# Graph attention and mixture of experts on one core: neighbour indices kept in each node's record instead of fetched block by block

## The chip, the cores and the metric

The kernel runs on one core of one Trainium2 chip. The metric is the device time of one launch in microseconds (us). The engines are TensorE (PE), VectorE (DVE), ScalarE (ACT), GpSimd (POOL) and SyncE (SP). SP, ACT and POOL also issue DMAs; indirect ones, whose row numbers are read from a tile, are issued by POOL alone.

## The reference, cut to what matters

The input is `x` (6250 nodes, 256 features) and 206250 edges `src -> dst`, sorted by `dst`. The first layer is graph attention, the second a mixture of 16 experts, of which each node uses two.

```python
h = jnp.einsum('nf,fhd->nhd', layernorm(x), W)          # 8 heads of 32
a_src = jnp.sum(h * att_src, axis=-1)
a_dst = jnp.sum(h * att_dst, axis=-1)
e = jax.nn.leaky_relu(a_src[src] + a_dst[dst], 0.2)
alpha = softmax of e over the edges of each dst
out = segment_sum(h[src] * alpha[:, :, None], dst) + bias
x = x + relu(out)
x = x + moe(layernorm(x))                               # top 2 of 16 experts, then a layernorm
```

So each node needs the rows `h[src]` of all its edges. Since the edges are sorted by `dst`, the numbers of a node's neighbours stand side by side in `src`, from the node's start on.

## The kernel before

There are three stages, each a block of five instruction streams with a barrier behind it.

**`build_graph`** normalises `x` and projects it to `table`, whose row is `h` and `a_src` of a node (264 words). Beside that it finds for each node where its edges start: POOL gathers 49 pieces of `dst` (L334), DVE counts in them (L415) and writes `start` (L420). DVE and PE then sort the nodes by degree: DVE makes the class table (L435) and a running count over it (L438), PE and DVE find each node's place (L454), and DVE writes the places of seven blocks at a time to `position_i` (L458). POOL waits for them and scatters one record per node to DRAM in the order of degree, in 49 indirect DMAs (L343). A record is `RROW` words: `x`, `a_dst`, start, degree and node number.

**`attend`** walks over the 49 blocks of 128 nodes, largest degree first. A block has as many slots as its largest degree, and up to 64 slots (`W`) are one window. SP loads the records of block b into `recb` (L734), but only once DVE has finished block b - 2 (`after(sp, y_ready, b - 1)`; `y_ready` comes with L984). POOL has a program of its own: for each slot one indirect DMA fetches a table row for each of the 128 nodes (L815), by the column `nbr[:, p, s]` of neighbour numbers; slots that a block does not have are jumped over. The numbers themselves come by another indirect DMA, `fetch_nbrs` (L780, L783, L784), which POOL issues for the next block between the fourth and the fifth slot of this one. At the head of each block POOL also works out `win_next` (L810). DVE waits for a block's rows, does the softmax (L919 to L945), weighs the rows (L950) and closes the block (L957 to L984); PE adds up the rows (L1067).

**`experts`** runs the experts and the last layernorm. Ahead of it POOL dispatches the first part of the nodes (L843).

```python
sp.dma_start(recb[:, p, :], records[bass.ds(b * P, P), :])          # L734
nc.gpsimd.indirect_dma_start(rows[p][:, s, :], None, table[:, :],   # L815
    bass.IndirectOffsetOnAxis(ap=nbr[:, p, s:s + 1], axis=0))
```

Of the kernel before, what the change touches and what calls it, by code (L numbers as in the profile page):

```python
# [13 lines left out]
P = 128  # L14
# [10 lines left out]

TROW = D + H
WCOL = D + 2 * H
RROW = D + H + 4
C_ADST, C_START, C_DEG, C_ID = D, D + H, D + H + 1, D + H + 2

SEG = 454
NSEG = E // SEG
# [3 lines left out]
W = 64  # L36
GW = W // GS
EDGE_PAD = SEG + W
NEG = -1.0e30
MASK = -2.0e30  # L40

# [102 lines left out]
def build_graph(nc, outer, g):  # L144
# [9 lines left out]
    with ExitStack() as ctx:  # L154
# [33 lines left out]
        full_seg = sb("full_seg", [P, NB])  # L188
        seg_at = sb("seg_at", [P, NB], I32)
        seg_row = spare(SRING * SEG).bitcast(I32).rearrange("p (r s) -> p r s", r=SRING)  # L190
        junk = spare(2 * SEG).rearrange("p (b s) -> p b s", b=2)
        in_seg = sb("in_seg", [P, NB])
        start = sb("start", [P, NB + 1])
        deg = sb("deg", [P, NB])
# [42 lines left out]
        adst_ready = sem("adst_ready")  # L237
        h_stored = [sem(f"h_stored{j}") for j in range(B1)]
        start_ready = sem("start_ready")
        end_spread = sem("end_spread")  # L240
        classes_ready = sem("classes_ready")
        counted = sem("counted")
# [55 lines left out]
        def _(pool):  # L298
# [32 lines left out]
            for t in range(NB):  # L331
                if t >= SRING:
# [2 lines left out]
                                             bass.IndirectOffsetOnAxis(ap=seg_at[:, t:t + 1], axis=0)  # L335
                                             ).then_inc(seg_gathered[t % SRING], 16)

            pool.wait_ge(adst_ready, NB)
            for k in range(NB // B1):
                pool.wait_ge(position_ready, k + 1)  # L340
                for j in range(B1):
                    t = k * B1 + j
                    nc.gpsimd.indirect_dma_start(records[:, :], bass.IndirectOffsetOnAxis(ap=position_i[:, t:t + 1], axis=0),  # L343
                                                 rec[:, t, :], None).then_inc(records_stored, 16)
# [3 lines left out]
        def _(dve):  # L348
# [57 lines left out]
            def normalise(k):  # L406
                for j in range(B1):
# [12 lines left out]
            nc.vector.scalar_tensor_tensor(out=start[:, 0:NB], in0=full_seg[:], scalar=float(SEG), in1=in_seg[:],  # L420
                                           op0=ALU.mult, op1=ALU.add).then_inc(start_ready, 1)
            dve.wait_ge(start_ready, 1)
            dve.wait_ge(end_spread, 1)
            own.do(nc.vector.tensor_tensor(deg[:], ps_small[:, 0:NB], start[:, 0:NB], ALU.subtract))
            own.settle()
# [144 lines left out]
def attend(nc, outer, g):  # L570
# [10 lines left out]
    MOST_BEFORE = E // GS + 2 * NB  # L581
    MOST_SLOTS = E + 2 * NB
    SLOTS_AFTER = PART + 1
    POOL_STEPS = 3
    WINDOW_STEPS = 14
    BLOCK_STEPS = 10
    GATE_STEPS = 15
# [1 line left out]
    with ExitStack() as ctx:  # L589
        def sb(name, shape, dt=F32):  # L590
            return ctx.enter_context(nc.sbuf_tensor(name, shape, dt))

        def sem(name):
            return ctx.enter_context(nc.semaphore(name))
# [1 line left out]
        rows = [arena[:, i * W * TROW:(i + 1) * W * TROW].rearrange("p (s r) -> p s r", r=TROW) for i in range(2)]  # L596
        recb = sb("recb", [P, 2, RROW])
        zeros = sb("zeros", [P, D])
        starts = sb("starts", [P, NB], I32)
        win_at = sb("win_at", [P, 2], I32)  # L600
        win_was = sb("win_was", [P, 2], I32)
        win_next = sb("win_next", [P, 2], I32)
        shift = sb("shift", [P, 2], I32)
        nbr = sb("nbr", [P, 2, W], I32)
        logit = sb("logit", [P, W, H])
        mask = sb("mask", [P, W])
        left = sb("left", [P, 1])
# [41 lines left out]
        cleared = [sem(f"cleared{p}") for p in range(2)]  # L649
        pool_filled = sem("pool_filled")  # L650
        own_pool = [sem(f"own_pool{p}") for p in range(2)]
        starts_loaded = sem("starts_loaded")
        rec_loaded = [sem(f"rec_loaded{p}") for p in range(2)]
        nbr_loaded = [sem(f"nbr_loaded{p}") for p in range(2)]
        rows_gathered = [sem(f"rows_gathered{p}") for p in range(2)]
# [43 lines left out]
        def windows_for(eng, slots):  # L699
            return eng.snap((slots + (W - 1)) >> (W.bit_length() - 1), min_val=1, max_val=MOST_WINDOWS)  # L700
# [11 lines left out]
        def slots_before_of(eng, b):  # L712
            return before(eng, 3, b, MOST_SLOTS)
# [7 lines left out]

        @block.sync
        def _(sp):
            with nc.allow_non_contiguous_dma(reason="one word of each record"):
                sp.dma_start(starts[:].unsqueeze(2), records[:, C_START:C_START + 1].bitcast(I32).rearrange("(b p) o -> p b o", p=P)
                             ).then_inc(starts_loaded, 16)
            sp.dma_start(bias_b[:], bias.rearrange("(o d) -> o d", o=1).partition_broadcast(P)).then_inc(consts, 16)
            sp.dma_start(gate_bb[:], gate_b.rearrange("(o d) -> o d", o=1).partition_broadcast(P)).then_inc(consts, 16)
            sp.dma_start(gate_sb[:], gate_w.rearrange("(c p) x -> p c x", p=P)).then_inc(consts, 16)
# [19 lines left out]
            sp.wait_ge(pool_filled, 4)  # L749
# [22 lines left out]

        @block.gpsimd
        def _(pool):
            def fetch_nbrs(p, steps, b):


                at = win_next[:, p:p + 1] if b is None else starts[:, bass.ds(b, 1)]
                steps.settle()
                steps.do(nc.gpsimd.tensor_tensor(win_at[:, p:p + 1], at, shift[:, 0:1], ALU.add))  # L780
                steps.settle()

                steps.do(nc.gpsimd.tensor_tensor(win_was[:, p:p + 1], win_at[:, p:p + 1], shift[:, 0:1], ALU.add))  # L783
                nc.gpsimd.indirect_dma_start(nbr[:, p, :], None, src_pad[:, :],  # L784
                                             bass.IndirectOffsetOnAxis(ap=win_at[:, p:p + 1], axis=0),
                                             bounds_check=E, oob_is_err=False).then_inc(nbr_loaded[p], 16)

            pool.wait_ge(blk_steps, 2)
            nc.gpsimd.memset(shift[:, 0:1], 0).then_inc(pool_filled, 1)
            nc.gpsimd.memset(shift[:, 1:2], W).then_inc(pool_filled, 1)  # L790
            nc.gpsimd.memset(nbr[:, :, :], 0).then_inc(pool_filled, 1)
            nc.gpsimd.memset(zeros[:], 0.0).then_inc(pool_filled, 1)
            pool.wait_ge(pool_filled, 4)
            pool.wait_ge(starts_loaded, 16)
            fetch_nbrs(0, Steps(pool, own_pool[0]), 0)

            def gather(b, p, k):
                slots = slots_of(pool, b)
                windows_before, slots_before = windows_before_of(pool, b), slots_before_of(pool, b)
                windows = windows_for(pool, slots)  # L800
                with nc.gpsimd.Fori(0, windows) as w:
                    with nc.gpsimd.If(w > 0):

                        pool.wait_ge(rows_gathered[p], (w * W + slots_before) * 16)
                        fetch_nbrs(p, Steps(pool, own_pool[p], (w + windows_before) * POOL_STEPS), None)
                    pool.wait_ge(nbr_loaded[p], (w + windows_before + 1) * 16)

                    pool.wait_ge(summed[p], w + windows_before + 1)

                    nc.gpsimd.tensor_tensor(win_next[:, p:p + 1], win_at[:, p:p + 1], shift[:, 1:2], ALU.add  # L810
                                            ).then_inc(own_pool[p], 1)
                    rest = pool.snap(slots - w * W)

                    def slot(s):
                        nc.gpsimd.indirect_dma_start(rows[p][:, s, :], None, table[:, :],  # L815
                                                     bass.IndirectOffsetOnAxis(ap=nbr[:, p, s:s + 1], axis=0)
                                                     ).then_inc(rows_gathered[p], 16)

                    slot(0)
                    for s in range(1, W):  # L820
                        if s == GS and not (isinstance(b, int) and b == NB - 1):

                            with nc.gpsimd.If(w < 1):
                                q = 1 - p
                                if isinstance(b, int) and b == 0:
                                    fetch_nbrs(q, Steps(pool, own_pool[q]), 1)
                                else:
                                    slots_q = slots_before_of(pool, b + 1)
                                    windows_q = windows_before_of(pool, b + 1)

                                    pool.wait_ge(rows_gathered[q], slots_q * 16)
                                    fetch_nbrs(q, Steps(pool, own_pool[q], windows_q * POOL_STEPS), b + 1)
                        with nc.gpsimd.If(rest > s):
                            slot(s)

            alternating(nc.gpsimd, NB, gather)

            pool.wait_ge(part_slots, 1)
            pool.wait_ge(rows_cleared, (MOST_0 + CLEAR - 1) // CLEAR + 2)
            for b in range(PART):  # L840
                pool.wait_ge(y_loaded[b % YRING], 16 * (b // YRING + 1))
# [751 lines left out]
```

## Time and profile before

| | |
|---|---|
| median of 3 runs | 3108.47 us (3104.52 to 3111.43) |
| the profiled execution | 3105.57 us, of which the span from first to last instruction is 3103.7 us |
| busy in the span | POOL 65%, PE 49%, DVE 46%, ACT 19% |
| gathers of table rows (L815) | 1643, 1583.1 us busy |
| fetches of neighbour numbers (L784) | 49, 51.3 us busy |

Times in the rows below are in us from the start of the span unless marked ns. A row of the timeline reads: start, duration, engine, line, operation, output <- input, and in brackets how long the engine stood idle before it and what ended that. Engines with a q behind the name (SPq) are the engine's own sequence of DMA issues.

### The profile page before, as it was taken

To read this page: it belongs to the slowest core of one execution; us is meant where nothing else is said; L and a number is where in the kernel's file an instruction comes from. 1 tells how busy PE (TensorE), PEld (TensorE's weight loads), DVE (VectorE), ACT (ScalarE), POOL (GpSimd) and SP (SyncE) were. 2 spreads that over 40 slices of the span, in tenths; PEclk is the share of its full clock that TensorE was granted. 3 is DMA by queue.
4 is the path that set the end of the run, shared out by engine and by line. 5 is a ranking of instruction groups with operands and counts; after the bars stand their busy time and mean duration, and the time that the engine had idled before them with its cause. 6 is when DMAs were issued, how large, how long until landed. Compare 5 with 4: busy or idle time off the path is not lost. (4 is left out here: it accounts for less than half of the span.)

```text
span 3103.7 us, 40728 instructions
## 1 busy us (share of the span) xinstructions
PE 1514.1 (49%) x5619; PEld 924.5 (30%) x5620; DVE 1417.1 (46%) x3886; ACT 593.1 (19%) x1424; POOL 2032.9 (65%) x2230
## 2 busy tenths in 40 slices
PE   1750353443443434443544344444444328999970
PEld 1540121121221211211222112122222117998870
DVE  8730353535354543554454555555555520113625
ACT  0400001010101101101110111111111115666752
POOL 2466777777777777777777777777777744003716
PEclk9855676676766766766766666766676659999995
DMA  5524444444444444444444444444444475224624
GB/s 157 186 87 113 117 116 132 114 132 116 132 114 132 114 129 132 115 128 128 131 115 129 128 129 128 129 129 128 126 128 130 155 255 211 71 69 142 218 93 142
DMA packets 224461, 409.87 MB, mean 132 GB/s; under 512 B 49663, under 2 KB 141865, under 8 KB 224262
## 3 DMA queue, kind: packets, MB, share of 16 engines
q0 software_dynamic: 98640, 276.64, 31.4%
q1 hardware_dynamic: 96564, 101.08, 10.1%
q10 hardware_dynamic: 29216, 31.73, 2.9%
q14 instruction: 31, 0.25, 0.0%
q8 instruction: 10, 0.16, 0.0%
HBM read 316.78 MB, written 94.17 MB: 132 GB/s over the span
## 5 line engine op out<-in xcount | busy, mean ns | idle before, releaser
L815 POOL DMA_INDIRECT arena<-table,nbr x1643 | 1583.1, 964 | 494.3 <-issue 494.0
L1067 PE MATMUL bank<-arena,ident 128*128 (+1 forms) x1712 | 854.0, 663 | 989.3 <-DVE arena L950 989.3
L1067 PEld LDWEIGHTS bank<-arena,ident 128*128 128x128 f32 x1712 | 362.0, 215 | 1446.3 <-DVE arena L950 994.8
L950 DVE TENSOR_TENSOR arena<-arena,bank x428 | 488.4, 1213 | 8.2 <-issue 8.2
L1347 POOL DMA_INDIRECT taken<-queue_out,slot x98 | 97.7, 997 | 312.4 <-DVEq L1464 220.7
L919 DVE TENSOR_TENSOR logit<-arena,recb 128x512 f32<-128x512 f32 x49 | 33.9, 693 | 514.1 <-DMA arena<-table,nbr 513.1
L1555 PE MATMUL bank<-xT,w_now 128*128 128x128 f32 x1824 | 230.7, 281 | 16.1 <-ACT xT L1501 16.1
L1555 PEld LDWEIGHTS bank<-xT,w_now 128*128 128x128 f32 x1824 | 219.1, 197 | 18.2 <-ACT xT L1501 16.4
L1565 PE MATMUL bank<-arena,hT 128*128 x912 | 219.5, 384 | 4.6 <-DVE rows_out L1421 4.6
L1421 DVE TENSOR_TENSOR rows_out<-bank,b_b 128x256 f32<-128x256 f32 x114 | 48.4, 424 | 346.5 <-DMA queue_out<-rows_out 315.5
L1565 PEld LDWEIGHTS bank<-arena,hT 128*128 128x128 f32 x912 | 167.3, 194 | 23.8 <-issue 5.2
L957 DVE TENSOR_TENSOR acc<-acc,bank 128x256 f32<-128x256 f32 x49 | 20.6, 421 | 319.5 <-PEq L1078 319.5
L1040 PE MATMUL bank<-ident,xy_out 128*128 128x128 f32 x98 | 33.7, 447 | 272.0 <-DVE xy_out L984 271.9
L1497 ACT COPY w_now<-arena 128x1024 f32 x114 | 119.2, 1046 | 188.3 <-issue 110.4
L1016 ACT ACTIVATE fade<-drop 128x8 f32<-128x8 f32 x49 | 10.2, 208 | 726.4 <-DVE logit L933 726.4
L1508 ACT ACTIVATE hT<-bank,b_cols 128x128 f32<-128x128 f32 x456 | 130.5, 369 | 41.7 <-PE bank L1555 37.6
L1022 ACT ACTIVATE square<-xy_out,neg_mean 128x256 f32<-128x256 f32 x49 | 24.9, 508 | 582.0 <-DVE ids L978 582.0
L1007 ACT ACTIVATE ratio<-gap 128x1 f32<-128x1 f32 x49 | 9.9, 203 | 573.1 <-DVE gap L869 573.1
L1040 PEld LDWEIGHTS bank<-ident,xy_out 128*128 128x128 f32 x98 | 14.2, 204 | 277.1 <-DVE xy_out L984 277.1
L334 POOL DMA_INDIRECT arena<-dst_pad,seg_at x49 | 47.2, 963 | 69.3 <-DVE seg_at L372 40.7
L1016 ACT ACT_TABLE_LOAD x49 | 62.9, 1283 | 151.3 <-PEq L154 103.1
L343 POOL DMA_INDIRECT records<-arena,position_i x49 | 47.7, 973 | 54.9 <-DVE position_i L458 40.3
(237 smaller groups left out, 1910.2 us busy)
## 6 DMA issues: line engine op xcount, KB each, us to landing
arena<-table,nbr POOLq DMA_INDIRECT x1643
queue_in<-zeros SPq DMA_DIRECT2D x49, 384.0 KB, 3.6
arena<-in_L_ffn_w_dram ACTq DMA_DIRECT2D x32, 512.0 KB, 10.9
rows_in<-queue_in SPq DMA_DIRECT2D x114, 128.0 KB
queue_out<-rows_out ACTq DMA_DIRECT2D x114, 128.0 KB
queue_out<-zeros SPq DMA_DIRECT2D x49, 256.0 KB, 4.0
xy<-xy_out SPq DMA_DIRECT2D x49, 256.0 KB, 4.0
xy_in<-xy SPq DMA_DIRECT2D x49, 256.0 KB, 2.8
```

What stands on the lines that cost most here:

```text
L343: nc.gpsimd.indirect_dma_start(records[:, :], bass.IndirectOffsetOnAxis(ap=position_i[:, t:t + 1], axis=0), rec[:, t, :], None).then_inc(r ...
L815: nc.gpsimd.indirect_dma_start(rows[p][:, s, :], None, table[:, :], bass.IndirectOffsetOnAxis(ap=nbr[:, p, s:s + 1], axis=0)).then_inc(row ...
L950: nc.vector.tensor_tensor(slots, slots, prob[:, bass.ds(i * GS, GS), :].unsqueeze(3).to_broadcast([P, GS, H, HD]), ALU.mult).then_inc(weig ...
L1016: nc.scalar.activation(fade[:], drop[:], ACT.Exp).then_inc(probs_ready[p], 1)
L1040: last = nc.tensor.transpose(ps_y[:, c * P:(c + 1) * P], xy_out[:, p, D + c * P:D + (c + 1) * P], ident[:])
L1067: last = nc.tensor.matmul(ps_sum[p][:, :].rearrange("p (s d) -> p s d", s=2), ident[:], rows[p][:, bass.ds(i * GS + c, 2), 0:D], start=(st ...
L1347: nc.gpsimd.indirect_dma_start(taken[:, b % RING, c, :], None, queue_out[:, :], bass.IndirectOffsetOnAxis(ap=slot[:, c, b:b + 1], axis=0)) ...
L1421: nc.vector.tensor_tensor(rows_out[:, p, :], ps_down[p][:, 0:D], b2_b[:, bass.ds(e, 1), :].rearrange("p o d -> p (o d)"), ALU.add).then_in ...
L1497: nc.scalar.copy(w1_now[:, p, :, :], w1_sb[:, bass.ds(e, 1), :, :].rearrange("p o c f -> p (o c) f")).then_inc(w1_ready, 1)
L1508: last = nc.scalar.activation(hT[:, 1 - p, c, :], ps_up[1 - p][:, c * P:(c + 1) * P], ACT.Relu, bias=b1_cols[:, bass.ds(e * FC + c, 1)])
L1555: last = nc.tensor.matmul(ps_up[1 - p][:, f * P:(f + 1) * P], w1_now[:, 1 - p, c, f * P:(f + 1) * P], xT[:, 1 - p, c, :], start=(c == 0), ...
L1565: last = nc.tensor.matmul(ps_down[p][:, 0:D], hT[:, p, c, :], w2_sb[:, bass.ds(e, 1), c, :].rearrange("p o d -> p (o d)"), start=(c == 0), ...
```

## The change

The record grows by 64 words, which hold the node's first 64 neighbour numbers. `build_graph` fetches them: DVE copies the starts to an integer tile `start_i`, POOL fetches 64 numbers for each node in 49 more indirect DMAs into the record tile `rec`, and waits until all have landed before it scatters the first record. In `attend` the gathers read the numbers from `recb`. POOL therefore waits for SP's load of the records (`rec_loaded`) at the head of each block. `fetch_nbrs`, the tiles `nbr`, `starts`, `win_at`, `win_was`, `win_next`, the load of `starts` and the work of L780, L783, L784 and L810 are gone; only a block with over 64 slots fetches again, in `next_nbrs`.

```diff
+RROW = D + H + 4 + W
+C_ADST, C_START, C_DEG, C_ID, C_NBR = D, D + H, D + H + 1, D + H + 2, D + H + 4
...
+            pool.wait_ge(start_ready, 2)
+            for t in range(NB):
+                nc.gpsimd.indirect_dma_start(rec[:, t, C_NBR:C_NBR + W].bitcast(I32), None, src_pad[:, :],
+                                             bass.IndirectOffsetOnAxis(ap=start_i[:, t:t + 1], axis=0)
+                                             ).then_inc(nbr_fetched, 16)
+
             pool.wait_ge(adst_ready, NB)
+            pool.wait_ge(nbr_fetched, 16 * NB)
             for k in range(NB // B1):
                 pool.wait_ge(position_ready, k + 1)
...
             dve.wait_ge(start_ready, 1)
+            nc.vector.tensor_copy(start_i[:], start[:, 0:NB]).then_inc(start_ready, 1)
...
-            with nc.allow_non_contiguous_dma(reason="one word of each record"):
-                sp.dma_start(starts[:].unsqueeze(2), records[:, C_START:C_START + 1].bitcast(I32).rearrange("(b p) o -> p b o", p=P)
-                             ).then_inc(starts_loaded, 16)
...
             def gather(b, p, k):
...
+                pool.wait_ge(rec_loaded[p], 16 * (k + 1))
+                nc.gpsimd.sem_inc(pool_filled, 1)
                 with nc.gpsimd.Fori(0, windows) as w:
                     with nc.gpsimd.If(w > 0):
 
                         pool.wait_ge(rows_gathered[p], (w * W + slots_before) * 16)
-                        fetch_nbrs(p, Steps(pool, own_pool[p], (w + windows_before) * POOL_STEPS), None)
-                    pool.wait_ge(nbr_loaded[p], (w + windows_before + 1) * 16)
+                        next_nbrs(p, pool.snap((w + windows_before - k) & 4095, min_val=0, max_val=4095))
 
                     pool.wait_ge(summed[p], w + windows_before + 1)
-
-                    nc.gpsimd.tensor_tensor(win_next[:, p:p + 1], win_at[:, p:p + 1], shift[:, 1:2], ALU.add
-                                            ).then_inc(own_pool[p], 1)
...
-                                                     bass.IndirectOffsetOnAxis(ap=nbr[:, p, s:s + 1], axis=0)
+                                                     bass.IndirectOffsetOnAxis(ap=recb[:, p, C_NBR + s:C_NBR + s + 1].bitcast(I32), axis=0)
...
-                        if s == GS and not (isinstance(b, int) and b == NB - 1):
...
-                                    pool.wait_ge(rows_gathered[q], slots_q * 16)
-                                    fetch_nbrs(q, Steps(pool, own_pool[q], windows_q * POOL_STEPS), b + 1)
```

**Place one** is POOL's program in `build_graph`, from the last gathers of `dst` pieces to the first record scatters. Before:

```order
L334 DMA arena<-dst_pad,seg_at 128x454 [waits seg_counted] x42
L343 DMA records<-arena,position_i 6272x268 [waits position_ready,adst_ready]
L343 DMA records<-arena,position_i 6272x268 x6
L343 DMA records<-arena,position_i 6272x268 [waits position_ready]
L343 DMA records<-arena,position_i 6272x268 x6
```

And now, where `arena<-src_pad,start_i` are the fetches of neighbour numbers:

```order
L337 DMA arena<-dst_pad,seg_at 128x454 [waits seg_counted] x42
L343 DMA arena<-src_pad,start_i 128x64 [waits start_ready]
L343 DMA arena<-src_pad,start_i 128x64 x48
L353 DMA records<-arena,position_i 6272x332 [waits position_ready,nbr_fetched,adst_ready]
L353 DMA records<-arena,position_i 6272x332 x6
L353 DMA records<-arena,position_i 6272x332 [waits position_ready]
```

The 49 fetches stand between the two groups, and the first scatter has one wait more.

**Place two** is POOL's program in `attend` from the head of block 1 to its first gather of table rows. Before:

```order
L801 UNCONDITIONAL_BRANCH
L802 COMPARE_AND_BRANCH
L804 ISA
L78 REGISTER_ALU [waits rows_gathered1]
L780 TENSOR_TENSOR win_at<-win_next,shift 128x1 [waits own_pool1]
L78 REGISTER_ALU
L783 TENSOR_TENSOR win_was<-win_at,shift 128x1 [waits own_pool1]
L784 DMA nbr<-src_pad,win_at 128x64
L802 UNCONDITIONAL_BRANCH
L806 ISA
L810 TENSOR_TENSOR win_next<-win_at,shift 128x1 [waits summed1,nbr_loaded1]
L815 DMA arena<-table,nbr 128x264
```

And now (the rows from L802 to L790 are jumped over in a block's first window):

```order
L799 UNCONDITIONAL_BRANCH [waits rec_loaded1]
L800 COMPARE_AND_BRANCH
L802 ISA
L784 TENSOR_TENSOR recb<-recb,shift 128x1 [waits rows_gathered1]
L785 REGISTER_ALU
L787 DMA recb<-src_pad,recb 128x64 [waits own_pool1]
L790 REGISTER_ALU
L800 UNCONDITIONAL_BRANCH [waits nbr_loaded1]
L805 REGISTER_ALU
L810 DMA arena<-table,recb 128x264 [waits summed1]
```

The head of a block now waits for the records, and the addition of L810 is gone from ahead of the first gather.

**Place three** is the same program between the fourth slot and the fifth, from the last register loads to the fifth gather. Before:

```order
L691 TENSOR_LOAD plan
L691 ISA x2
L831 REGISTER_ALU
L78 REGISTER_ALU [waits rows_gathered0]
L780 TENSOR_TENSOR win_at<-starts,shift 128x1 [waits own_pool0]
L78 REGISTER_ALU
L783 TENSOR_TENSOR win_was<-win_at,shift 128x1 [waits own_pool0]
L784 DMA nbr<-src_pad,win_at 128x64
L823 UNCONDITIONAL_BRANCH
L833 COMPARE_AND_BRANCH
L815 DMA arena<-table,nbr 128x264
```

And now:

```order
L810 DMA arena<-table,recb 128x264
L816 UNCONDITIONAL_BRANCH
L816 COMPARE_AND_BRANCH
L810 DMA arena<-table,recb 128x264
L816 UNCONDITIONAL_BRANCH
```

Everything between the two gathers is gone, and the fifth follows the fourth as any other.

## Rows read from the trace of the kernel before

**Rows 1.** Windows by stage; busy us per engine, the attention's gather loop

```profile
core 0: us, PE busy (x) PEld busy (x) DVE busy (x) ACT busy (x) POOL busy (x), PEclk, DMA share, GB/s
243.00:2433.00 2190.00, 938.81 (x2065) 422.82 (x2065) 1058.72 (x2810) 224.56 (x428) 1674.41 (x1836) 0.68 0.44 125
```

**Rows 2.** Groups by line on POOL: busy us, mean ns, idle before

```profile
L815 POOL DMA_INDIRECT arena<-table,nbr x1643 | 1583.1, 964 | 494.3 <-issue 494.0 <-DMA arena<-table,nbr 0.3
L784 POOL DMA_INDIRECT nbr<-src_pad,win_at x49 | 51.3, 1047 | 16.1 <-issue 16.1
```

**Rows 3.** Timeline, POOL and DVE, head of block 7

```profile
654.04 0.95 POOL L815 DMA_INDIRECT arena<-table,nbr  x1 [0.30 <-issue]
...
655.36 0.96 POOL L815 DMA_INDIRECT arena<-table,nbr  x1 [0.15 <-issue]
...
657.75 0.69 DVE L923 SCALAR_TENSOR_TENSOR logit<-logit 128x512 f32<-128x512 f32 x1
657.88 1.39 POOL L815 DMA_INDIRECT arena<-table,nbr  x1 [0.30 <-issue]
...
659.57 0.95 POOL L815 DMA_INDIRECT arena<-table,nbr  x1 [0.30 <-issue]
...
660.59 0.70 DVE L933 TENSOR_TENSOR logit<-logit,top_new 128x512 f32<-128x512 f32 x1
660.82 0.52 POOL L783 TENSOR_TENSOR win_was<-win_at,shift 128x1 int32<-128x1 int32 x1
...
662.74 0.42 DVE L942 TENSOR_TENSOR acc<-acc,fade 128x256 f32<-128x256 f32 x1
662.88 1.10 POOL L815 DMA_INDIRECT arena<-table,nbr  x1 [0.30 <-issue]
```

**Rows 4.** Timeline of the graph build, DVE and POOL

```profile
124.71 0.21 DVE L420 SCALAR_TENSOR_TENSOR start<-full_seg,in_seg 128x49 f32<-128x49 f32 x1
...
131.80 6.69 DVE L435 TENSOR_TENSOR arena<-iota_key,key 128x6272 bf16<-128x6272 f32 x1
138.53 13.22 DVE L438 TENSOR_TENSOR_SCAN arena<-arena 128x6272 bf16<-128x6272 bf16 x1
...
159.82 0.17 DVE L458 CAST position_i<-position 128x7 int32<-128x7 f32 x1
...
160.84 1.01 POOL L343 DMA_INDIRECT records<-arena,position_i  x1 [40.27 <-DVE position_i L458]
...
222.16 0.97 POOL L343 DMA_INDIRECT records<-arena,position_i  x1 [0.30 <-issue]
```

**Rows 5.** Timeline of the attention's start, SP's issues and POOL

```profile
233.12 0.40 SPq L725 DMA_DIRECT2D starts<-records  x1
...
233.57 3.15 SPq L727 DMA_DIRECT2D bias_b<-in_L_gnn_bias_dram  x1
...
237.71 0.47 SPq L734 DMA_DIRECT2D recb<-records  x1
...
239.58 1.06 POOL L784 DMA_INDIRECT nbr<-src_pad,win_at  x1 [0.57 <-issue]
...
243.47 0.97 POOL L815 DMA_INDIRECT arena<-table,nbr  x1 [0.15 <-issue]
```

**Rows 6.** Line L784, issue to landing of its DMAs

```profile
DMA to landing us min/median/max: 2.3/2.5/3.5
```

**Rows 7.** Timeline, SP's record loads and POOL's first gathers, blocks 20 and 48

```profile
1272.90 0.34 SPq L734 DMA_DIRECT2D recb<-records  x1
...
1284.46 0.96 POOL L815 DMA_INDIRECT arena<-table,nbr  x1 [0.15 <-issue]
...
2403.72 0.35 SPq L734 DMA_DIRECT2D recb<-records  x1
...
2405.13 0.96 POOL L815 DMA_INDIRECT arena<-table,nbr  x1 [0.15 <-issue]
```

More of the change, by code:

```diff
@@ L27 @@
 WCOL = D + 2 * H
-RROW = D + H + 4
-C_ADST, C_START, C_DEG, C_ID = D, D + H, D + H + 1, D + H + 2
 SEG = 454
@@ L190, in build_graph @@
         seg_row = spare(SRING * SEG).bitcast(I32).rearrange("p (r s) -> p r s", r=SRING)
-        junk = spare(2 * SEG).rearrange("p (b s) -> p b s", b=2)
+        junk = sb("junk", [P, 2, SEG])
+        start_i = sb("start_i", [P, NB], I32)
         in_seg = sb("in_seg", [P, NB])
@@ L239, in build_graph @@
         start_ready = sem("start_ready")
+        nbr_fetched = sem("nbr_fetched")
         end_spread = sem("end_spread")
@@ L583, in attend @@
     SLOTS_AFTER = PART + 1
-    POOL_STEPS = 3
     WINDOW_STEPS = 14
@@ L598, in attend @@
         zeros = sb("zeros", [P, D])
[L599 to L604, printed above, removed]
+        shift = sb("shift", [P, 1], I32)
         logit = sb("logit", [P, W, H])
@@ L651, in attend @@
         own_pool = [sem(f"own_pool{p}") for p in range(2)]
-        starts_loaded = sem("starts_loaded")
         rec_loaded = [sem(f"rec_loaded{p}") for p in range(2)]
@@ L747, in load @@
                     sp.dma_start(xy[bass.ds(b * P - 2 * P, P), :], xy_out[:, p, :]).then_inc(xy_stored[p], 16)
-            sp.wait_ge(pool_filled, 4)
+            sp.wait_ge(pool_filled, 2)
             alternating(sp, NB, load)
@@ L774, in _, with next_nbrs @@
         def _(pool):
[L775 to L785, printed above, removed]
-                                             bounds_check=E, oob_is_err=False).then_inc(nbr_loaded[p], 16)
[L788 to L795, printed above, removed]
+            pool.wait_ge(blk_steps, 2)
+            nc.gpsimd.memset(shift[:], W).then_inc(pool_filled, 1)
+            nc.gpsimd.memset(zeros[:], 0.0).then_inc(pool_filled, 1)
+            pool.wait_ge(pool_filled, 2)
+            def next_nbrs(p, later):
+                at = recb[:, p, C_START:C_START + 1].bitcast(I32)
+                nc.gpsimd.tensor_tensor(at, at, shift[:], ALU.add).then_inc(own_pool[p], 1)
+                pool.wait_ge(own_pool[p], later)
+                nc.gpsimd.sem_inc(pool_filled, 1)
+                nc.gpsimd.indirect_dma_start(recb[:, p, C_NBR:C_NBR + W].bitcast(I32), None, src_pad[:, :],
+                                             bass.IndirectOffsetOnAxis(ap=at, axis=0),
+                                             bounds_check=E, oob_is_err=False).then_inc(nbr_loaded[p], 16)
+                pool.wait_ge(nbr_loaded[p], later * 16)
+                nc.gpsimd.sem_inc(pool_filled, 1)
             def gather(b, p, k):
@@ L800, in gather @@
                 windows = windows_for(pool, slots)
+                pool.wait_ge(rec_loaded[p], 16 * (k + 1))
+                nc.gpsimd.sem_inc(pool_filled, 1)
                 with nc.gpsimd.Fori(0, windows) as w:
@@ L804, in gather @@
                         pool.wait_ge(rows_gathered[p], (w * W + slots_before) * 16)
-                        fetch_nbrs(p, Steps(pool, own_pool[p], (w + windows_before) * POOL_STEPS), None)
-                    pool.wait_ge(nbr_loaded[p], (w + windows_before + 1) * 16)
+                        next_nbrs(p, pool.snap((w + windows_before - k) & 4095, min_val=0, max_val=4095))
                     pool.wait_ge(summed[p], w + windows_before + 1)
-                    nc.gpsimd.tensor_tensor(win_next[:, p:p + 1], win_at[:, p:p + 1], shift[:, 1:2], ALU.add
-                                            ).then_inc(own_pool[p], 1)
+                    nc.gpsimd.sem_inc(pool_filled, 1)
                     rest = pool.snap(slots - w * W)
@@ L820, in gather @@
                     for s in range(1, W):
-                        if s == GS and not (isinstance(b, int) and b == NB - 1):
[L823 to L829, printed above, removed]
-                                    pool.wait_ge(rows_gathered[q], slots_q * 16)
-                                    fetch_nbrs(q, Steps(pool, own_pool[q], windows_q * POOL_STEPS), b + 1)
                         with nc.gpsimd.If(rest > s):
```

## The prediction

> **What bounds the kernel now.** I read the windows by stage first, then the groups by line on POOL, then the timeline at three places. The gather loop is 2190 us of the span of 3103.7 us, and POOL is busy in 1674 us of it, more than any other engine [rows 1]. The rest is no wait: the 1643 gathers have 494 us of idle time before them, and all but 0.3 us of it is "issue", 0.30 us before each [rows 2]. So the loop is a string of DMA instructions on POOL, 0.95 + 0.30 = 1.25 us each, and what is added or taken away between two of them moves the end. The graph build is unlike that: POOL's first record scatter, at 160.84, came after 40.27 us of idle time, and from it POOL issued 49 scatters back to back, until 223.13 [rows 4].
>
> **The gather loop, what is removed.** At block 7 the fourth gather ends at 660.52 and the fifth starts at 662.88; 0.30 us of that gap is ordinary, so the fetch costs 2.06 us [rows 3]. The addition at the head (L810) opens a gap of 0.37 us between the end of one gather at 654.99 and the next at 655.36, where 0.30 would be: 0.07 us. That is 2.13 us in each of 48 blocks, 102 us. There are 49 fetches for 49 blocks [rows 2], so no block has over 64 slots, and the new code for a second window never runs.
>
> **Not all of it comes back.** One gather took 1.39 us and one 1.10, where 0.95 is usual, and L783 took 0.52 us [rows 3]. Each began while DVE ran an instruction with two inputs in SBUF (L923, L942, L933), and the gathers ended 0.82 us after that instruction: 657.75 + 0.69 + 0.82 = 659.26 against 659.27, and 662.74 + 0.42 + 0.82 = 663.98, which is what was measured. So such a DVE instruction holds back a POOL instruction that wants to read its index. Now I lay the new gathers on DVE's old times, which hang on the landing of the last row. They start at 655.29, 656.54, 657.79, and 0.04 us after L923's start the third is held until 658.44 and ends at 659.26, a stall of 0.52 us. The fourth ends at 660.51; the fifth, at 660.81, falls into L933 and ends at 661.29 + 0.82 = 662.11, a stall of 0.35 us. The sixth, at 662.41, is through before L942. That is 0.87 us of stalls where before, outside L783, there were 0.44 + 0.15 = 0.59. So a block gains 2.13 - 0.28 = 1.85 us, and 48 blocks 89 us.
>
> **The new wait at the head of a block.** POOL now needs the records of block b, which SP asks for when DVE has closed block b - 2. At block 20 SP issued them at 1272.90 and the first gather was at 1284.46, 11.6 us later; at block 48 only 1.4 us lie between [rows 7]. A small DMA lands 2.5 us after its issue [rows 6]; with a little for the larger record I take 3. So the wait costs nothing in most blocks and about 1.5 us in each of the last two or three: 3 us. Behind it on POOL wait all gathers of the block, and behind these DVE. The loop gains 89 - 3 = **86 us**.
>
> **The start of the attention.** Before, POOL waited for the load of the starts, did two additions, fetched (239.58) and gathered first at 243.47 [rows 5]. SP's issue of `bias_b` took 3.15 us just behind that load of 6272 single words; the issues before and after take 0.40 and 0.47. Without it SP can issue the records at about 235, and the first gather follows some 3 us later, near 238.5. If the issue of 3.15 us stays, it is 241. I take a gain of **5 us** (2 to 6).
>
> **The graph build, what is added.** The starts are written at 124.92 [rows 4]. The copy to integers takes 0.2 us like its kind, and POOL wakes 0.85 us after its releaser (159.99 to 160.84), so the first fetch is at 126.0. No fetch of this size stands in the stage; its nearest row is the gather of a table row, 1.25 us a piece. 49 of them undisturbed would have the last start at 126.0 + 48 x 1.25 = 186. The first scatter waits for its landing; a fetch at 239.58 let the next gather go at 243.47 after one addition, so I take 3.5 us and get 189.5, which is **29 us** later than 160.84. That is the lower bound.
>
> But DVE runs L435 from 131.80 to 138.49 and L438 from there to 151.75, both with two inputs in SBUF. By the stalls above, five fetches (126.0 to 131.0) get through before; the sixth is held until 138.49 and ends at 139.3; the seventh starts at 139.6, is held by L438 and ends at 151.75 + 0.82 = 152.57. The other 42 follow from 152.87, the last at 152.87 + 41 x 1.25 = 204.1, and the first scatter is at 207.6, **47 us** late. Nothing hides this: the scatters are as many as before, POOL issues them one after the other, and the attention waits behind them. Their pace should stay, since the time of such an instruction doesn't follow the row's size in the rows of L343 and L815 (0.97 us and 0.95). Holds longer than 0.7 us are not shown by this trace, so both bounds are kept; I take the upper, since the same kind of DVE instruction held POOL in each of the three cases above. The Trainium skill (SBUF — State Buffer, section Who interferes with whom) states that a VectorE instruction with two SBUF inputs contends with a GpSimd instruction that reads SBUF, and that whoever issued first keeps the port for the whole instruction. By that rule the holds last as long as L435 and L438 and the build costs 47 us; by the rows alone it could be anything from 29 to 47. For holds of up to 0.7 us the trace agrees.
>
> **The sum.** 47 - 5 - 86 = -44 us. Against the profiled execution's 3105.57 that gives 3062 us. The median of the runs was 2.9 us higher than that execution, and I leave it at **3062**.
>
> **Rivals.**
>
> *The long DVE instructions don't hold the fetches.* Then the build costs 29 us and the sum is 3105.6 + 29 - 5 - 86 = 3044. For it speaks only that nothing here shows POOL beside an instruction of 7 or 13 us. The Trainium skill (same page and section) gives it a reason: it infers that `tensor_tensor` takes only the read interface while descriptor generation needs the write interface. The stretched gathers speak against it, since they read indices.
>
> *The gathers don't fall into DVE's instructions.* Where the stalls stay at 0.59 us less what L783 hid, a block gains 2.13 us or a little more, the loop 102 - 3 = 99 to 103, and the time is 3045 to 3049. The stalls hang on tenths of a microsecond between DVE and POOL; before they made the mean gather 964 ns where 950 is usual, 14 ns x 1643 = 23 us in all [rows 2, 3]. Both rivals together give 3028.
>
> *The new wait takes the gain (slower than before).* POOL's head start over DVE shrinks from block to block. If the records came so late that POOL stood 1 us on average in each of 47 blocks beyond what is counted, that is 47 us and the gain is gone; 2 us would give 3062 + 94 = 3156. With 11.6 us of room in the middle, this needs a landing of some 9 us and more. The records are a quarter larger, but 2.5 us speaks against it.
>
> *A slower gather.* The index column now lies in the record tile. 27 ns more for each of 1643 gathers would cancel 44 us; no row shows any such effect, and the gathers of different tiles have the same 0.95.
>
> **How the numbers follow.** My forecast has a chance of 0.58, with its own range of 3050 to 3074; fetches not held 0.13 (3044); gathers that miss DVE 0.16 (3046); both 0.04 (3028); the wait or a slower gather making it slower 0.05; and 0.04 for a remainder near no change. Both rivals on the fast side lie close together, so the range 3036 to 3080 leaves out no more than 2 in 10. What a measurement can tell of this kernel is about 0.2%, 6 us. Faster by more than that 0.91, within it 0.04, slower 0.05.
>
> **What would show it.** In the changed kernel's profile: the 6th and 7th fetch some 7 and 13 us long, and the first scatter near 208 (189 if they aren't held); the last scatter 47 us later than before; the first gather 5 us sooner after the barrier; the loop 2104 us long where it was 2190; a gap of 0.30 us at each block's head but for the last few; the mean of a gather near 973 ns and not 964 (0.28 x 48 / 1643 = 8 ns more). The prediction is wrong if POOL shows idle time released by the load of the records in the middle of the loop, or if the fetches take more than 1.25 us each.

## The result, and the profile after

The changed kernel takes 3065.21 us (median of 4 runs, 3063.05 to 3068.0) against 3108.09 before (now also a median of 4 runs): a ratio of 0.9863, with a 95% interval of 0.9846 to 0.9880, or 43 us less. The forecast was 3062 us, which the median meets to 3 us. Its profiled execution took 3068.0 us, the longest of its four, and has a span of 3066.2 us, 37.5 less than the 3103.7 before; by the traces the change is therefore worth 6.5 us less than the 44 that were forecast. The stages show where the 37.5 us come from.

The first is the graph build, in POOL's timeline of the changed kernel (here L343 is a fetch of neighbour numbers and L353 a record scatter, which was L343 in the kernel before):

```profile
125.64 0.95 POOL L343 DMA_INDIRECT arena<-src_pad,start_i  x1 [4.87 <-DVE start_i L433]
...
130.64 0.94 POOL L343 DMA_INDIRECT arena<-src_pad,start_i  x1 [0.30 <-issue]
131.89 7.38 POOL L343 DMA_INDIRECT arena<-src_pad,start_i  x1 [0.30 <-issue]
139.58 12.89 POOL L343 DMA_INDIRECT arena<-src_pad,start_i  x1 [0.31 <-issue]
152.77 0.95 POOL L343 DMA_INDIRECT arena<-src_pad,start_i  x1 [0.30 <-issue]
...
204.03 0.94 POOL L343 DMA_INDIRECT arena<-src_pad,start_i  x1 [0.30 <-issue]
...
207.22 1.01 POOL L353 DMA_INDIRECT records<-arena,position_i  x1 [2.24 <-issue]
...
268.62 0.97 POOL L353 DMA_INDIRECT records<-arena,position_i  x1 [0.30 <-issue]
```

Five fetches take 0.95 us, the sixth 7.38, the seventh 12.89, and the rest again 0.94 or 0.95. The first record scatter is at 207.22 and was at 160.84 [rows 4], 46.4 us later; the last one is as much later. The start of the attention follows, SP's issues and the first gather:

```profile
280.17 0.34 SPq L728 DMA_DIRECT2D bias_b<-in_L_gnn_bias_dram  x1
...
281.80 0.34 SPq L735 DMA_DIRECT2D recb<-records  x1
...
285.72 0.99 POOL L810 DMA_INDIRECT arena<-table,recb  x1 [3.95 <-POOLq L806]
```

The issue of `bias_b` takes 0.34 us where it took 3.15 [rows 5]. From the last scatter's start to the first gather there are 17.1 us (268.62 to 285.72), where there were 21.3 (222.16 to 243.47): 4.2 us gained.

Third, the gather loop. It runs from 285.72 to 2397.3, 2111.6 us, and took 2189.9 (243.47 to 2433.3): 78.3 us less. Its window, and the groups by line on POOL:

```profile
286.00:2397.00 2111.00, 945.97 (x2067) 425.72 (x2067) 1059.60 (x2812) 225.40 (x429) 1595.64 (x1643) 0.69 0.46 130
```

```profile
L810 POOL DMA_INDIRECT arena<-table,recb x1643 | 1596.3, 972 | 519.3 <-issue 512.6 <-POOLq L806 4.0 <-DMA recb<-records 2.7
...
L343 POOL DMA_INDIRECT arena<-src_pad,start_i x49 | 64.7, 1321 | 19.5 <-issue 14.3 <-DVE start_i L433 4.9 <-DMA arena<-src_pad,start_i 0.3
```

POOL issues nothing but the 1643 gathers now. Two numbers have grown against [rows 2]: the mean gather takes 972 ns instead of 964, 13.2 us in sum, and there is new idle time. The head of block 7, the place of [rows 3], shows the first:

```profile
684.06 0.95 POOL L810 DMA_INDIRECT arena<-table,recb  x1 [0.30 <-issue]
...
686.48 0.69 DVE L906 SCALAR_TENSOR_TENSOR logit<-logit 128x512 f32<-128x512 f32 x1
686.56 1.43 POOL L810 DMA_INDIRECT arena<-table,recb  x1 [0.30 <-issue]
...
688.30 0.94 POOL L810 DMA_INDIRECT arena<-table,recb  x1 [0.30 <-issue]
...
689.32 0.68 DVE L916 TENSOR_TENSOR logit<-logit,top_new 128x512 f32<-128x512 f32 x1
689.55 1.27 POOL L810 DMA_INDIRECT arena<-table,recb  x1 [0.30 <-issue]
...
691.13 0.95 POOL L810 DMA_INDIRECT arena<-table,recb  x1 [0.30 <-issue]
```

The third and the fifth gather of the block are the stretched ones, by 0.48 and 0.32 us, and each ends 0.82 us after the DVE instruction in which it began. The second is the wait for the records. The line of their load says who waited for it, and the timeline shows the last block:

```profile
  POOL arena L810: 16.8, 16
```

```profile
2365.47 0.35 SPq L735 DMA_DIRECT2D recb<-records  x1
...
2368.99 1.43 POOL L810 DMA_INDIRECT arena<-table,recb  x1 [2.48 <-issue]
```

The line's 16.8 us and 16 times need care. Nine of the 16 are ordinary gaps of 0.30 us in which a load happened to land (the 2.7 us <-DMA recb<-records of L810 above); the other seven are waits, 14.0 us with the ordinary gap in them. The wait of 3.95 us at the start is not among them, since it is put down to POOLq L806. Summed over the timeline, the gaps at the block heads are 12.8 us longer than 0.30 us each; the first such gap is at block 35, and nearly all of the 12.8 us lie at blocks 40 and 43 to 48. The time from the load's issue to the gather is 3.5 us in the last block. The timeline puts these waits down to "issue", since the instruction with the wait is a branch ahead of the gather; only the load's own line names POOL.

The sum of the stages is 46.4 - 4.2 - 78.3 = -36.1 us; behind the loop the experts' part is 668.9 us long and was 670.4, which makes -37.6 against the spans' -37.5.

### The profile page after: what moved, and what is told of

It reads as the page before. It is cut to its first block and busy times, and to the rows that moved or that the text cites. A ratio compares the mean times of both kernels' runs of the same rounds, so it can differ in the third digit from the quotient of the medians.

```text
span 3066.2 us, 39991 instructions
## 1 busy us (share of the span) xinstructions
PE 1519.4 (50%) x5619; PEld 926.8 (30%) x5620; DVE 1416.9 (46%) x3887; ACT 592.9 (19%) x1424; POOL 2016.9 (66%) x2081
## 5 line engine op out<-in xcount | busy, mean ns | idle before, releaser
L810 POOL DMA_INDIRECT arena<-table,recb x1643 | 1596.3, 972 | 519.3 <-issue 512.6
L933 DVE TENSOR_TENSOR arena<-arena,bank x428 | 488.4, 1213 | 8.2 <-issue 8.2
L902 DVE TENSOR_TENSOR logit<-arena,recb 128x512 f32<-128x512 f32 x49 | 33.9, 693 | 427.7 <-DMA arena<-table,recb 427.2
L1491 ACT ACTIVATE hT<-bank,b_cols 128x128 f32<-128x128 f32 x456 | 130.5, 369 | 42.0 <-PE bank L1538 37.6
L343 POOL DMA_INDIRECT arena<-src_pad,start_i x49 | 64.7, 1321 | 19.5 <-issue 14.3
```

Source lines behind the costliest of these rows:

```text
L343: nc.gpsimd.indirect_dma_start(rec[:, t, C_NBR:C_NBR + W].bitcast(I32), None, src_pad[:, :], bass.IndirectOffsetOnAxis(ap=start_i[:, t:t + ...
L933: nc.vector.tensor_tensor(slots, slots, prob[:, bass.ds(i * GS, GS), :].unsqueeze(3).to_broadcast([P, GS, H, HD]), ALU.mult).then_inc(weig ...
L1491: last = nc.scalar.activation(hT[:, 1 - p, c, :], ps_up[1 - p][:, c * P:(c + 1) * P], ACT.Relu, bias=b1_cols[:, bass.ds(e * FC + c, 1)])
```

## The experiments

My theory had three parts: the fetches cost 46 us in the build, of which some 18 are holds (the time that POOL's instruction stands still until a DVE instruction ends) by two DVE instructions with two SBUF inputs (the kernel's tiles lie in the on-chip memory SBUF, its matmul sums in a second one, PSUM); such instructions of DVE also stretch gathers; and the wait for records takes 13 us in the late blocks. The rivals to it stand with each experiment. Each ratio is to the kernel before on the same chip.

**The build half alone.** The kernel before, with the larger record and the fetches in the build; the loop fetches its own numbers again.

```diff
 # build_graph as in the changed kernel, attend as in the kernel before
+            for t in range(NB):
+                nc.gpsimd.indirect_dma_start(rec[:, t, C_NBR:C_NBR + W].bitcast(I32), None, src_pad[:, :], ...
```

> The build half of the change alone: 49 fetches of neighbour numbers into the larger record, with the gather loop of before, which fetches them once more for each block. Theory (the fetches cost POOL 46 us in the graph build, of which 18 are two holds by DVE, and the loop is untouched by it): 3108 + 47 = 3155 us, with the first record scatter near 207. Rival (the larger record also slows its scatters, its loads or the loop): over 3162.

It takes 3153.33 us (3152.77 to 3155.54) against 3105.58, a ratio of 1.0154 (1.0137 to 1.0171), or 47.8 us more. The first scatter and the loop's window:

```profile
206.85 1.01 POOL L352 DMA_INDIRECT records<-arena,position_i  x1 [2.25 <-issue]
```

```profile
290.00:2480.00 2190.00, 939.27 (x2065) 423.02 (x2065) 1059.59 (x2810) 224.86 (x428) 1675.10 (x1837) 0.68 0.45 126
```

The scatter is 46.0 us later than before and the loop (290.46 to 2479.6) is 2189.2 us long, as before. So the larger record costs its loads and scatters nothing beside the fetches. If the two halves add up, 47.8 us lost in the build and 43 gained by the whole leave some 91 us for the other half; that half was not run by itself.

**DVE's long instructions in pieces.** The changed kernel, with the class table in 16 instructions and the running count in 32. The count starts anew with each class, so the pieces need nothing from each other.

```diff
-            nc.vector.tensor_tensor(classes[:, :, :], ...).then_inc(classes_ready, 1)
-            dve.wait_ge(classes_ready, 1)
-            nc.vector.tensor_tensor_scan(running..., carry..., classes..., 0.0, ALU.mult, ALU.add).then_inc(running_ready, 1)
+            for i in range(16):
+                a, b = i * KC, (i + 1) * KC
+                nc.vector.tensor_tensor(classes[:, a:b, :], ...).then_inc(classes_ready, 1)
+                dve.wait_ge(classes_ready, i + 1)
+            for i in range(32):
+                a, b = i * KR, (i + 1) * KR
+                nc.vector.tensor_tensor_scan(running[:, a:b, :]..., ...).then_inc(running_ready, 1)
+                dve.wait_ge(running_ready, i + 1)
...                                       # PE waits for all 16 and all 32 pieces
```

> The changed kernel with DVE's class table made in 16 pieces and the running count in 32, of some 0.5 us each and with a wait between them, instead of one instruction each. Theory (a fetch is held for as long as one DVE instruction with two SBUF inputs runs): no fetch longer than 1.5 us, some 16 get through in the stretch that now lets 2 through, first scatter near 192 instead of 207, time 3065 - 15 = 3050 us. Rival (the two long fetches wait for something else, such as their DMAs' queue, or the holds go on across pieces): first scatter at 207 or later, 3065 us or more.

It takes 3041.94 us (3038.57 to 3045.89), a ratio of 0.9797 (0.9781 to 0.9814) to before and some 21 us less than the changed kernel's ratio gives on this chip (0.9863 x 3105.58 = 3063.0). All fetches as a group, and the first scatter:

```profile
L343 POOL DMA_INDIRECT arena<-src_pad,start_i x49 | 46.3, 945 | 19.5 <-issue 14.3 <-DVE start_i L433 4.8 <-DMA arena<-src_pad,start_i 0.3
```

```profile
188.06 1.00 POOL L353 DMA_INDIRECT records<-arena,position_i  x1 [2.24 <-issue]
```

The two long fetches are gone and the mean is 945 ns: 64.7 - 46.3 = 18.4 us of busy time, and the scatter is 19.2 us sooner. The data, the DMAs and their number are the same, so it was DVE's single long instruction that held each of them. The scatter came 4 us sooner than expected, since I had priced each fetch among the pieces with a short hold of its own, and only one has any (0.06 us). The time was 8 us under the expected 3050. The trace puts the other 4 and more into the loop, which is 6.1 us shorter (2105.5) though its code is the same: its gathers sum to 1587.2 us and not 1596.3, while the waits at the block heads grew to 16 us.

**The records asked for earlier.** SP loads a block's records when DVE has done its last read of the old ones, and not when the block is closed.

```diff
-                after(sp, y_ready, b - 1)
+                after(sp, mean_ready, (b - 1) * 2)
                 sp.dma_start(recb[:, p, :], records[bass.ds(b * P, P), :]).then_inc(rec_loaded[p], 16)
...
+                    sp.wait_ge(y_ready, b - 1)
                     sp.dma_start(xy[bass.ds(b * P - 2 * P, P), :], xy_out[:, p, :]).then_inc(xy_stored[p], 16)
```

> The changed kernel, where SP asks for a block's records as soon as DVE has read the last of the old ones (two instructions before its final wait for ScalarE, 3.1 us earlier), and waits for the finished rows only ahead of their store. Theory (POOL waits 13 us in the last dozen blocks for records that land 3.5 us after their issue): the waits all but vanish, time 3065 - 11 = 3054 us. Rival (these gaps come from DVE or PE being late, and the records only show it): 3065 us, with the gaps handed on to another wait.

It takes 3054.8 us (3051.17 to 3060.53), a ratio of 0.9838 (0.9821 to 0.9854), some 8 us less than the changed kernel. Its load's line says:

```profile
  POOL arena L811: 6.5, 6
```

Four of these six are again ordinary gaps of 0.30 us; the other two are waits, of 1.34 us at block 46 and 3.98 at block 47. Over the timeline, the gaps at block heads are 5.0 us longer than 0.30 us each, where they were 12.8 us longer: most of the waits are gone, but not all. The loop is 13.4 us shorter (2098.2), of which 7.8 are these waits and 5.3 are gathers less stretched (1591.0 us in sum for 1596.3). In the medians 8 us arrive, with an interval of 5 us on each ratio, so the time alone barely shows the gain; the trace shows its place.

**The sums in PSUM.** The leaky ReLU reads one input from PSUM, so that the block's head has one long DVE instruction with two SBUF inputs (L902) instead of four.

```diff
-win.do(nc.vector.tensor_tensor(logit[:], rows[p][:, :, D:TROW], ...
+win.do(nc.vector.tensor_tensor(sums_ps, rows[p][:, :, D:TROW], ...              # PSUM
-win.do(nc.vector.scalar_tensor_tensor(out=logit[:], in0=logit[:], scalar=SLOPE, in1=logit[:], op0=ALU.mult, op1=ALU.max))
+win.do(nc.vector.tensor_scalar(logit[:], sums_ps, SLOPE, None, ALU.mult))
+win.do(nc.vector.tensor_tensor(sums_ps, sums_ps, logit[:], ALU.max))
-win.do(nc.vector.tensor_tensor(logit[:], logit[:], mask..., ALU.add))
+win.do(nc.vector.tensor_tensor(sums_ps, sums_ps, mask..., ALU.add))
...                                       # the maximum and its subtraction read sums_ps too
```

> The changed kernel with the sums ahead of the leaky ReLU kept in PSUM, and the leaky ReLU done in two instructions, so that only one of DVE's five long instructions at a block's head has two SBUF inputs; DVE has 0.6 us more per block. Theory (39 us of stretched gathers come from such instructions): stretch falls to under 12 us, time 3065 - 27 + 3 for the last DVE-bound blocks = 3041 us. Rival (the stretch comes from DMA traffic or from landing rows): stretch stays near 39 us, time 3065 to 3070 us.

It takes 3038.62 us (3034.86 to 3041.07), a ratio of 0.9778 (0.9762 to 0.9795), some 24 us less than the changed kernel; 3041 was expected. The gathers, and who waited for the records:

```profile
L811 POOL DMA_INDIRECT arena<-table,recb x1643 | 1560.2, 950 | 527.1 <-issue 519.5 <-POOLq L807 4.0 <-DMA recb<-records 3.7
```

```profile
  POOL arena L811: 24.7, 18
```

The mean gather is back at 950 ns, 36.1 us less in sum, though the same rows land by the same DMAs. The waits for records grew from 12.8 to some 21 us (the timeline's gaps at block heads, counted as before): POOL gains on DVE, whose chain became longer. The two together leave the 27 us by which the span is shorter (3039.2).

**The same edit in the kernel before.**

> The kernel before, with the sums in PSUM and the two-instruction leaky ReLU as in the last experiment. Theory (DVE's holds stretch 27 us of gathers and 15 us of the small POOL additions, and no record wait can appear here): the loop shortens by some 30 us, L783 falls from 0.52 to 0.2 us in most blocks, time 3106 - 30 = 3076 us. Rival (what the last experiment gained had to do with where the indices lie): under 10 us gained.

It takes 3079.86 us (3077.28 to 3082.95) against 3105.31, a ratio of 0.9917 (0.9901 to 0.9934), 25 us less. The gathers and L784 (once L783) there:

```profile
L816 POOL DMA_INDIRECT arena<-table,nbr x1643 | 1559.3, 949 | 494.2 <-issue 494.2
```

```profile
L784 POOL TENSOR_TENSOR win_was<-win_at,shift x49: 187/188/188, 238.8 to 2354.3; 128x1 int32<-128x1 int32 x49
```

The gathers read another tile here and gained 23.8 us as well, and the small addition, which took 0.52 us in [rows 3], takes 0.19 in all blocks. So the stretch has nothing to do with where the indices lie. The 5 us that are missing from the expected 30 lie with that addition. At block 7 the fetch behind it, before and here:

```profile
661.55 1.03 POOL L784 DMA_INDIRECT nbr<-src_pad,win_at  x1 [0.21 <-issue]
```

```profile
656.90 0.19 POOL L784 TENSOR_TENSOR win_was<-win_at,shift 128x1 int32<-128x1 int32 x1
657.63 1.02 POOL L785 DMA_INDIRECT nbr<-src_pad,win_at  x1 [0.55 <-issue]
```

The fetch starts 0.73 us after the addition's start in both (660.82 to 661.55, 656.90 to 657.63), so a hold of the addition was hidden and its end gave almost nothing back: the gap between the two gathers around the fetch is 2.36 us in most blocks of both kernels. The gathers' mean of 949 ns here and 950 in the changed kernel with the same edit also rules out the rival of a slower gather from the record tile.

**Pieces and early load together.**

> The changed kernel with the pieces and with the early load of the records together. Theory (the two costs are apart, one in the graph build, one in the last blocks): both gains add up, 3065 - 23 - 10 = 3032 us. Rival (the earlier start of the loop takes back one of them): 3038 us or more.

It takes 3034.56 us (3032.71 to 3035.75), a ratio of 0.9770 (0.9753 to 0.9786). Apart, the two gained 0.0066 and 0.0025 of the time before; together 0.0093. Within the intervals of 0.0017 on each they add up, and the expected 3032 us was met to 3 us.

**All three.**

> Pieces, early load and sums in PSUM together. Theory: 3065 - 23 - 27 gained apart, and of the 21 us of record waits that the sums in PSUM left, some 12 go: 3003 us, with DVE then the bound of the last ten blocks. Rival (DVE's longer chain costs what the gathers gain once POOL has no other wait): 3015 us or more.

It takes 3009.38 us (3005.19 to 3012.03), a ratio of 0.9686 (0.9670 to 0.9702) to before, the fastest of the study. Who waited for its record loads:

```profile
  POOL arena L819: 14.0, 13
```

Three of the 13 are waits and ten are ordinary gaps. The timeline's gaps at block heads are 11 us longer than 0.30 us each, all but 0.2 us of it in the last four blocks, where DVE's chain seems longer than a block's gathers. It missed the expected 3003 by 6 us. By the traces the build gave 18 us against the changed kernel (the first scatter at 189.15 for 207.22), where 23 were reckoned for the pieces, and the loop 35 us, where 39 were reckoned (27 for the sums and 12 for the waits); 11 us of waits were left and not 9.

**The records asked for later.** In the changed kernel SP issues the load behind the block's two zero fills.

```diff
                 after(sp, y_ready, b - 1)
-                sp.dma_start(recb[:, p, :], records[bass.ds(b * P, P), :]).then_inc(rec_loaded[p], 16)
+                nc.sync.sem_inc(pool_filled, 1)
...                                       # the zero fills of queue_in and queue_out
+                sp.dma_start(recb[:, p, :], records[bass.ds(b * P, P), :]).then_inc(rec_loaded[p], 16)
```

> The changed kernel, where SP asks for a block's records only after the two zero fills of that block, which puts them some 2 to 4 us later. Theory (each block whose room is smaller than the landing waits, and the room shrinks block by block): waits begin before block 30 and sum up to some 35 us instead of 13, time 3065 + 22 = 3087 us. Rival (only a fixed handful of late blocks is bound, by DVE and not by the load): 3070 us or less.

It takes 3090.54 us (3089.1 to 3091.28), a ratio of 0.9950 (0.9934 to 0.9967), which is 28 us more than the changed kernel and leaves 15 us of its gain. The load's line, and the landing of the same load in the kernel with the early load and here:

```profile
  POOL arena L811: 47.1, 21
```

```profile
DMA to landing us min/median/max: 2.2/2.5/3.6
```

```profile
DMA to landing us min/median/max: 3.1/4.4/5.2
```

The waits begin at block 24 instead of 35 and sum to some 41 us (the gaps at block heads, counted as before). The load is not only asked for later: behind the zero fills it also takes 4.4 us to land and not 2.5. So the order of SP's issues can take two thirds of the gain, 28 of 43 us. That the wait for records could have taken all of it no run shows.

## Why the prediction was right

**The build.** Predicted 47 us, measured 46.4. The holds came as reckoned: a sixth fetch of about 7 us and a seventh of about 13 (7.38 and 12.89), where the two bounds were 29 and 47. The trace of before had shown holds of at most 0.7 us. Beside those, what carried them over to 13 us was the rule of the Trainium skill (SBUF — State Buffer, Who interferes with whom) that whichever engine comes first keeps the port until its instruction ends; the two long fetches agree with it, and the pieces showed that it was these instructions. The rival in which the long instructions don't hold the fetches is out, for the `tensor_tensor` of 6.69 us as for the running count of 13.22. POOL's wake-up and the landing were within 0.5 us (125.64 for 126.0, 207.22 for 207.6). One sign of being wrong was worded as fetches of more than 1.25 us each; 47 of the 49 took 0.94 or 0.95, and the two others are the holds that the price contains.

**The start of the attention.** Predicted 5 us, measured 4.2. The records were issued 1.6 us after SP's first issue, as reckoned; the gather followed after 3.9 us and not 3 to 3.5.

**The loop, what is removed and what is handed back.** Predicted 102 us less 13 of new stalls; the gathers' sum grew by 13.2 us. Laying the new gathers on DVE's old times gave a stall of 0.52 us for the third gather and 0.35 for the fifth; they were 0.48 and 0.32. Without this step the sum would have been 3049 us. The rival in which gathers miss DVE's instructions is thereby out, and both edits with PSUM show that the stalls are DVE's. That the sum agrees to 0.2 us is partly luck. One block stood for 48, and the stretch of a block in the changed kernel runs from 0.3 to 1.5 us (block 0 apart). The third gather was laid 0.04 us behind the start of L923, and at that distance four gathers of the changed kernel were not held and one was; in fact it began 0.08 us behind. And the kernel with the pieces, whose loop has the same code, has gathers of 1587.2 us in sum, only 4.1 us above those of before.

**The wait for records.** This is the term that was mis-sized: 3 us predicted, 12.8 measured, more than the 8 us by which the loop gained less than 86. Two things were wrong in it. I took 3 us from issue to gather, and where POOL waited it is 3.5 to 3.8 in all but one block. And I held the room (the time from the load's issue to the gather) at the kernel before's 1.4 to 11.6 us [rows 7], though the change itself takes 1.85 us off each block's gathers, while DVE's chain stays: over blocks 16 to 34 the room is 2.0 us smaller on average, and the waits began at block 35 and not at 46. The early load and the late load move this term down and up as this reading asks. The waits lie in the last 14 blocks and not in the middle of the loop, which was the sign of being wrong. But the reason that the prediction gave against the rival, that it would need a landing of some 9 us, was too comfortable: with the late load the landing is 4.4 us and 28 us of the gain are gone.

**What partly offset it** stands in the trace of before. There the gaps around the fetches, each less the ordinary 0.30 us, sum to 103.2 us: 2.06 us in most blocks, as at block 7, but up to 3.5 in ten of the 48. With 3.5 us of gaps at the heads the removal was worth 106.7 us and not 102. Less 13.2 us of stretch, 12.8 of waits and 2.05 of one new idle stretch, this gives 78.6 against the measured 78.3. The new idle stretch lies ahead of the second gather of block 13:

```profile
977.22 1.35 POOL L810 DMA_INDIRECT arena<-table,recb  x1 [2.35 <-issue]
```

It is no wait for records, stands at the same gather in every kernel without the loop's fetches (2.31 to 2.36 us), and its cause is open. The experts' part was 1.5 us shorter, which no experiment was made for. So two errors in the loop partly cancel: the removal gave 5 us more than reckoned, and the waits and the idle stretch took 12 us more. And part of the agreement of 3062 with 3065 is luck in the medians, which differ by 43 us where the profiled spans differ by 37.5.

## What to carry to other kernels

Where POOL issues indirect DMAs one after the other, each of them is a term of the time (1.25 us here), and so is each long DVE instruction with two SBUF inputs that runs beside them: cut such an instruction into pieces, or put one input in PSUM. When a change makes an engine faster, lay its new instructions on the old times of the engines that it meets, and let the room of each wait shrink by what the change gains per step. Work moved out of a loop must be placed where its engine has room: POOL had 40 us idle in the build, and the fetches, 61 us and 18 more of holds, did not fit.

## What the runs showed of the hardware that was not expected

**Which instructions hold a gather.** In the loop of the changed kernel 128 gathers took 1.00 us or more. 126 of them began inside a DVE instruction with both inputs in SBUF, 0.04 us or more behind its start, and every one of the 126 ended 0.80 to 0.84 us after that instruction; the two others (at 1783.83 and 1785.44) lie beside none. The instruction that weighs the rows (L933) has one input in SBUF and one in PSUM, and runs 1.21 us, longer than any of those. At block 7:

```profile
692.22 11.40 DVE L933 TENSOR_TENSOR arena<-arena,bank  x10 [0.16 <-issue]
```

```profile
693.63 0.94 POOL L810 DMA_INDIRECT arena<-table,recb  x1 [0.30 <-issue]
```

394 gathers began while L933 ran, and the longest of them took 0.96 us. The kernel before gives the same picture: 381 such gathers, the longest of 0.96 us. So it is the second input in SBUF that holds, and not the length of the instruction.

**Pieces and fetches fall into step.** Each of DVE's pieces has two SBUF inputs and runs for 0.57 to 0.62 us, and yet 48 of the 49 fetches beside them and around them took 0.94 or 0.95 us. The pieces of the running count in the changed kernel with pieces, and fetches beside them; the first one shown is the one that was held, by a piece of the class table:

```profile
L454 DVE TENSOR_TENSOR_SCAN arena<-arena x32: 566/588/617, 142.4 to 161.8; 128x196 bf16<-128x196 bf16 x32
```

```profile
133.62 1.01 POOL L343 DMA_INDIRECT arena<-src_pad,start_i  x1 [0.30 <-issue]
...
141.18 0.94 POOL L343 DMA_INDIRECT arena<-src_pad,start_i  x1 [0.30 <-issue]
142.43 0.94 POOL L343 DMA_INDIRECT arena<-src_pad,start_i  x1 [0.30 <-issue]
143.68 0.94 POOL L343 DMA_INDIRECT arena<-src_pad,start_i  x1 [0.30 <-issue]
```

Three pieces one by one:

```profile
142.42 0.61 DVE L454 TENSOR_TENSOR_SCAN arena<-arena 128x196 bf16<-128x196 bf16 x1
143.06 0.57 DVE L454 TENSOR_TENSOR_SCAN arena<-arena 128x196 bf16<-128x196 bf16 x1
143.66 0.62 DVE L454 TENSOR_TENSOR_SCAN arena<-arena 128x196 bf16<-128x196 bf16 x1
```

Up to 136.85 the pieces start 0.60 us apart; here every second one, the one in whose first 0.02 us a fetch starts, is 0.04 to 0.05 us longer, and two pieces take the 1.25 us from one fetch to the next (32 take 19.94 us). So the two engines had fallen into step: one fetch was held for 0.06 us, and from 138.67 on a fetch costs every second piece some 0.04 us, and no piece costs POOL anything. In the two other kernels with pieces it went the same way, with one fetch of 1.11 us and one of 1.20 and all later ones at 0.94 or 0.95. Other sizes of pieces were not run, and it stays open whether pieces whose pairs are far from 1.25 us would do as well.
